# Attention queries of the later heads: computed plain, split once, and spread into the stack by transfers

## What was changed

The weights of the late query stage are no longer stacked: one product of plain weights gives the 128 channels of the 16 later heads (`q_hi`, `q_lo` hold their two parts), right after the first quad's queries. GpSimd clears the four later quads of `q_stack`, and twelve transfers on SyncE's queue copy the parts in, ahead of the twelve of the keys. In the first two steps maxima, turns, scores and low parts get other places, the banks of step 1's maxima are exchanged, and the low part (1, 2) moves from GpSimd to VectorE; in the prologue VectorE's `v 2` and `rows 2` change order.

```diff
--- before.py
+++ after.py
@@ -107,7 +107,7 @@
 
         ident16 = sb("ident16", [P, P], F16)
         wk_stack = sb("wk_stack", [P, NE, P], F32)
-        wq_stack = sb("wq_stack", [CG, MG, QUADS * P], F32)
+        wq_stack = sb("wq_stack", [CG, MG, P], F32)
         ones_sb = sb("ones_sb", [P, P], F32)
         half_pow = sb("half_pow", [P, HEADS], F32)
 
@@ -118,6 +118,7 @@
         aug = sb("aug", [P, 2, NT, W_ALL], F16)
         v_parts = sb("v_parts", [P, 2, NT, C + IP], F16)
         qT_sb = sb("qT_sb", [CG, MG, S], F32)
+        q_part = [sb(f"q_{part}", [P, S], F16) for part in ("hi", "lo")]
         ip_sq = sb("ip_sq", [P, NE, IP], F32)
         ip_rep = sb("ip_rep", [P, NE, HEADS * IP], F32)
         ip_n2 = sb("ip_n2", [P, IP], F32)
@@ -171,6 +172,7 @@
         ident_done = sem("ident_done")
         dve_init = sem("dve_init")
         wk_done, wq_done = sem("wk_done"), sem("wq_done")
+        q_zero = sem("q_zero")
         const_rows = sem("const_rows")
         squared = sem("squared")
         warm = sem("warm")
@@ -198,13 +200,13 @@
         def stages_of(text):
             return [tuple(int(w) if w.isdigit() else w for w in stage.split()) for stage in text.split(",")]
 
-        PE_ORDER = stages_of("""norms, k0 0, k1 0, k0 1, q 0, k0 2, m 0 0, m 0 1, k0 3, k1 1, m 0 2, m 0 3, v 0, turn 0, s 0, s 1, k1 2,
-            v 1, k1 3, v 2, s 2, v 3, s 3, v 4, q 1""")
-        ACT_ORDER = stages_of("""k0 0, k1 0, k0 1, q 0, k0 2, k0 3, rows 0, rows 1, k1 1, v 0, s 0, k1 2, s 1, v 1, k1 3, rows 2, v 2, s 2,
-            v 3, s 3, v 4, q 1, read 0""")
-        DVE_ORDER = stages_of("""norms, k0 0, k1 0, weights, k0 1, q 0, k0 2, m 0 0, m 0 1, k0 3, m 0 2, m 0 3, parts 0, k1 1, turned 0, v 0,
-            rows 1, k1 2, lo 0 0, v 1, k1 3, rows 2, v 2, lo 0 2, v 3, v 4, lo 0 3, m 1 0, q 1, m 1 1, m 1 2, m 1 3, parts 1, turned 1""")
-        POOL_ORDER = stages_of("""power, const 1, rest, const 2, unit, identity, scale 0, rows 0, const 3, const 4, lo 1, first 0, first 1,
+        PE_ORDER = stages_of("""norms, k0 0, k1 0, k0 1, q 0, q 1, k0 2, m 0 0, m 0 1, k0 3, k1 1, m 0 2, m 0 3, v 0, turn 0, s 0, s 1, k1 2,
+            v 1, k1 3, v 2, s 2, v 3, s 3, v 4""")
+        ACT_ORDER = stages_of("""k0 0, k1 0, k0 1, q 0, q 1, k0 2, k0 3, rows 0, rows 1, k1 1, v 0, s 0, k1 2, s 1, v 1, k1 3, rows 2, v 2, s 2,
+            v 3, s 3, v 4, read 0""")
+        DVE_ORDER = stages_of("""norms, k0 0, k1 0, weights, k0 1, q 0, q 1, k0 2, m 0 0, m 0 1, k0 3, m 0 2, m 0 3, parts 0, k1 1, turned 0, v 0,
+            rows 1, k1 2, lo 0 0, v 1, k1 3, v 2, rows 2, lo 0 2, v 3, v 4, lo 0 3, m 1 0, m 1 1, m 1 2, m 1 3, parts 1, turned 1""")
+        POOL_ORDER = stages_of("""power, const 1, const 2, unit, identity, scale 0, rows 0, const 3, const 4, lo 1, first 0, first 1,
             values 1""")
 
         def tally(order):
@@ -217,20 +219,20 @@
             for order in (PE_ORDER, ACT_ORDER, DVE_ORDER, POOL_ORDER))
 
 
-        BANKS = {("norms",): val_ps[1][:, 512 - IP:512], ("q", 0): sc_ps[0][:, 0, :], ("q", 1): val_ps[1]}
+        BANKS = {("norms",): val_ps[1][:, 512 - IP:512], ("q", 0): sc_ps[0][:, 0, :], ("q", 1): val_ps[1][:, 0:P]}
         BANKS.update({("k0", c): sc_ps[1][:, c % 2, :] for c in range(NCH)})
         BANKS.update({("k1", 0): val_ps[0], ("k1", 1): val_ps[1], ("k1", 2): val_ps[1], ("k1", 3): val_ps[1]})
         BANKS.update({("v", 0): val_ps[0], ("v", 1): max_ps[:, 1, :], ("v", 2): val_ps[0], ("v", 3): max_ps[:, 0, :],
                       ("v", 4): max_ps[:, 1, :]})
-        BANK_BEFORE = {("k0", 2): ("k0", 0), ("k0", 3): ("k0", 1), ("v", 0): ("k1", 0), ("k1", 1): ("norms",),
-                       ("v", 2): ("v", 0), ("k1", 2): ("k1", 1), ("v", 4): ("v", 1), ("k1", 3): ("k1", 2), ("q", 1): ("k1", 3)}
-        VALUES_AFTER = [("v", 2), ("q", 1)]
+        BANK_BEFORE = {("k0", 2): ("k0", 0), ("k0", 3): ("k0", 1), ("v", 0): ("k1", 0), ("q", 1): ("norms",), ("k1", 1): ("q", 1),
+                       ("v", 2): ("v", 0), ("k1", 2): ("k1", 1), ("v", 4): ("v", 1), ("k1", 3): ("k1", 2)}
+        VALUES_AFTER = [("v", 2), ("k1", NCH - 1)]
 
         def max_banks(m, c):
 
-            return sc_ps[0] if m < 2 and c % 2 == 1 else max_ps
-
-        MAX_AFTER = {(1, 0): ("v", 4)}
+            return sc_ps[0] if m < 2 and c % 2 != m else max_ps
+
+        MAX_AFTER = {(1, 1): ("v", 4)}
 
         V_PER = 3
         V_LAST = (NT + V_PER - 1) // V_PER - 1
@@ -253,7 +255,8 @@
             return [(P, s)] if s.stop < NT else [(P, slice(s.start, NT - 1)), (STACK, slice(NT - 1, NT))]
 
 
-        Q_QUADS = [slice(0, 1), slice(1, QUADS)]
+        FIRST_QUAD = slice(0, 1)
+        REST = slice(QUAD * DH, C)
 
 
         K_SIGN, K_LO, K_CONST, Q_SIGN, Q_LO, V_TAIL = (slice(i, i + 1) for i in range(6))
@@ -275,7 +278,7 @@
 
         def lo_on_pool(m, u):
 
-            return u == 1 or (m, u) == (1, 2)
+            return u == 1
 
         def lo_count(m, u):
 
@@ -347,13 +350,13 @@
                         work.append((lo_places[u], 4, "lo", n, u))
 
             if m == 0:
-                maximum(1, (0, 2, 4, 6), 10)
-                score(1, (12, 15, 18, 21), (18, 0, None, None))
-                maximum(2, (12, 15, 18, 21), None)
+                maximum(1, (0, 3, 5, 7), 13)
+                score(1, (14, 17, 20, 24), (17, 0, None, None))
+                maximum(2, (14, 17, 20, 24), None)
             elif m == 1:
-                work.extend([(4, 0, "turn", 2), (4, 1, "rows", 2), (2, 0, "lo", 1, 3)])
-                score(2, (5, 10, 15, 19), (12, 0, 24, None))
-                maximum(3, (5, 10, 15, 19), 24)
+                work.extend([(5, 0, "turn", 2), (5, 1, "rows", 2), (5, 4, "lo", 1, 2), (6, 4, "lo", 1, 3)])
+                score(2, (7, 11, 15, 19), (14, 0, 25, None))
+                maximum(3, (7, 11, 15, 19), 25)
             elif m + 1 < PAIRS:
                 score(m + 1, (1, 6, 11, 16), (7, 0, 20, 24))
                 if m == 2:
@@ -391,17 +394,24 @@
             for at in (0, 64):
                 sp.dma_start(c_rows[at:at + TAIL, NT - 1, :], ctx[T_TAIL:T, :]).then_inc(rows_in[2], 16)
 
-            def stack_rows(quad, r, part):
+            def stack_rows(stack, quad, r, part):
 
                 own = slice((quad - 1) * QUAD * DH, quad * QUAD * DH)
-                sp.dma_start(k_stack[r:P:KINDS, quad, 0:TK], part[own, :]).then_inc(quad_in[quad], 16)
+                sp.dma_start(stack[r:P:KINDS, quad, 0:part.shape[1]], part[own, :]).then_inc(quad_in[quad], 16)
+
+            sp.wait_ge(pro_act, ACT_AT["q", 1])
+            sp.wait_ge(pro_dve, DVE_AT["q", 1])
+            sp.wait_ge(q_zero, 1)
+            for quad in range(1, QUADS):
+                for r, part in ((0, q_part[0]), (1, q_part[0]), (2, q_part[1])):
+                    stack_rows(q_stack, quad, r, part)
 
             sp.wait_ge(pro_act, ACT_AT["k1", NCH - 1])
             sp.wait_ge(pro_dve, DVE_AT["k1", NCH - 1])
             for quad in range(1, QUADS):
                 sp.wait_ge(const_rows, quad)
                 for r, part in ((0, k_part[0]), (1, k_part[1]), (2, k_part[0])):
-                    stack_rows(quad, r, part)
+                    stack_rows(k_stack, quad, r, part)
             sp.dma_start(output_sb[:], output_in).then_inc(output_landed, 16)
             sp.dma_start(image_sb[:], image_in).then_inc(image_landed, 16)
             sp.dma_start(bout_sb[:], bout).then_inc(bout_landed, 16)
@@ -411,6 +421,7 @@
             nc.gpsimd.memset(c_rows[:, NT - 1, :], 0.0).then_inc(pool_init, 1)
 
             nc.gpsimd.memset(half_pow[:], -0.5)
+            nc.gpsimd.memset(q_stack[:, 1:QUADS, :], 0.0).then_inc(q_zero, 1)
             nc.gpsimd.memset(max_cols[:], 0.0)
             nc.gpsimd.memset(aug[:, 0, :, ONE0:ONE0 + 1], X_SCALE)
             nc.gpsimd.memset(aug[:, 1, :, ONE0:ONE0 + 1], 0.0)
@@ -423,15 +434,8 @@
             nc.gpsimd.memset(aug[32:TAIL, 0, NT - 1, ONE0:ONE0 + 1], X_SCALE).then_inc(pool_init, 1)
             pool.wait_ge(pool_init, 4)
             pool.wait_ge(first_landed, 16)
-            stack_weights(nc.gpsimd, wk_stack[:, 1, :], wk_first[:, 1, :], Q_QUADS[0]).then_inc(wk_done, 1)
+            stack_weights(nc.gpsimd, wk_stack[:, 1, :], wk_first[:, 1, :], FIRST_QUAD).then_inc(wk_done, 1)
             nc.gpsimd.tensor_tensor(ip_sq[:], ip_cols, ip_cols, ALU.mult).then_inc(squared, 1)
-
-            def rest():
-                pool.wait_ge(query_landed, 16)
-                pool.wait_ge(wq_done, 1)
-                for g in range(MG):
-                    last = stack_weights(nc.gpsimd, wq_stack[:, g, :], wq_plain[:, g, :], Q_QUADS[1])
-                last.then_inc(wq_done, 1)
 
             def image_norm():
                 pool.wait_ge(pro_dve, DVE_AT["norms",])
@@ -480,8 +484,6 @@
                     image_norm()
                 if name[0] == "const":
                     nc.gpsimd.memset(k_stack[:, name[1], :], -1.0 / S_SCALE).then_inc(const_rows, 1)
-                if name[0] == "rest":
```

(41 more changed lines are left out.)

## The computation

```python
q = heads(hidden_states @ W_q)
k_t = heads(text_ehs @ W_k)
v_t = heads(text_ehs @ W_v)
scores_t = jnp.einsum('bhsd,bhtd->bhst', q, k_t) * attn_scale
probs_t = jax.nn.softmax(scores_t, axis=-1)
text_out = jnp.einsum('bhst,bhtd->bhsd', probs_t, v_t)
k_ip, v_ip = heads(ip_ehs @ W_k_ip), heads(ip_ehs @ W_v_ip)
attn_scores = jnp.einsum('bhsd,bhnd->bhsn', q, k_ip) * attn_scale
qsem = _l2norm(jnp.einsum('bhst,bte->bhse', probs_t, text_ehs))
sem = jnp.einsum('bhse,bne->bhsn', qsem, _l2norm(ip_ehs))
probs_ip = jax.nn.softmax(attn_scores + SEM_SCALE * sem, axis=-1)
probs_ip = probs_ip * spatial_mask[None, None, :, None]
ip_out = jnp.einsum('bhsn,bhnd->bhsd', probs_ip, v_ip)
out = (text_out + ip_out) @ W_out + b_out + residual
```

## The kernel as it stood

| what | value |
|---|---|
| time, median of 3 runs | 151.56 us (151.56 to 151.93) |
| profiled execution: its time, span of its slowest core | 151.6 us, 149.8 us |
| spans of the eight cores | 147.6 to 149.8 us |
| busy: TensorE, VectorE, ScalarE, GpSimd | 142.1, 94.0, 88.3, 53.6 us |
| value products (L993, L994, L996) | 71.9, 71.4, 66.7 us in overlapping records |

### Profiler output for the unedited kernel

The page is one execution under the profiler, slowest core; times in us unless marked ns, Lnnn a source line. Parts: engine busy times, 40 slices in busy tenths (PEclk is TensorE's granted clock), DMA queues, the critical chain, the costliest instruction groups (busy, mean ns, idle before and its releaser), DMA issues.

```text
span 149.8 us, 3198 instructions; the slowest of 8 cores (147.6 to 149.8 us)
## 1 busy us (share of the span) xinstructions
PE 142.1 (95%) x1293; PEld 107.2 (72%) x1293; DVE 94.0 (63%) x175; ACT 88.3 (59%) x178; POOL 53.6 (36%) x63
## 2 busy tenths in 40 slices
PE   7599979999899999999999999999999999999992
PEld 7494457795576677777777787777777788788761
DVE  0114796698779478966864884776776655253752
ACT  3014559971197596875856948939938854920240
POOL 4515993542009561061151330520610610518110
PEclk9959999999999999999999999999999999999999
DMA  4899600066500000000000000000000000000000
GB/s 84 179 255 288 228 24 7 10 169 173 147 4 2 4 2 0 4 0 0 4 0 0 0 4 0 0 4 0 0 4 0 2 4 0 0 4 0 0 2 22
DMA packets 4845, 6.12 MB, mean 41 GB/s; under 512 B 835, under 2 KB 4238, under 8 KB 4830
## 3 DMA queue, kind: packets, MB, share of 16 engines
q1 hardware_dynamic: 4302, 5.47, 13.6%
q10 hardware_dynamic: 528, 0.44, 1.2%
HBM read 4.55 MB, written 0.08 MB: 31 GB/s over the span
## 4 chain that ended last, share of the span: by engine, by line
PE 78%; DVE 9%; DMA 4%; ACT 4%; POOL 2%; issue 1%; SPq 0%; DVEq 0%
PE val_ps L993 21%; PE val_ps L994 18%; PE val_ps L996 16%; DVE mx L709 5%; DMA cT_raw<-in_ctxT 4%; PE sc_ps L963 4%; PE max_ps L942 4%; PE val_ps L865 3%; PE max_ps L885 3%; POOL p_lo L296 2%; PE sc_ps L865 2%; ACT p L563 1%; PE val_ps L853 1%; PE val_ps L885 1%; ACT p_hi L565 1%
## 5 line engine op out<-in xcount | busy, mean ns | idle before, releaser
L993 PE MATMUL val_ps<-aug,p_hi 128*128 128x269 f16 (+1 forms) x260 | 71.9, 280 | 0.1
L994 PE MATMUL val_ps<-aug,p_hi 128*128 128x269 f16 (+1 forms) x260 | 71.4, 278 | 0.0
L996 PE MATMUL val_ps<-aug,p_lo 128*128 128x269 f16 x240 | 66.7, 278 | 0.0
L709 DVE TENSOR_REDUCE mx<-max_ps 128x2 f32<-128x800 f32 (+1 forms) x36 | 35.6, 990 | 21.1 <-PE max_ps L942 21.1
L563 ACT ACTIVATE p<-sc_ps 128x1024 f32<-128x1024 f32 (+1 forms) x40 | 34.9, 872 | 12.0 <-PE sc_ps L963 11.9
L565 ACT ACTIVATE p_hi<-sc_ps 128x1024 f16<-128x1024 f32 (+1 forms) x40 | 34.9, 872 | 0.0
L302 POOL COPY aug<-v_parts 128x208 f16<-128x208 f16 (+2 forms) x21 | 9.2, 440 | 65.3 <-PE val_ps L994 65.3
L993 PEld LDWEIGHTS val_ps<-aug,p_hi 128*128 128x128 f16 (+1 forms) x260 | 25.4, 98 | 8.9 <-issue 0.7
L994 PEld LDWEIGHTS val_ps<-aug,p_hi 128*128 128x128 f16 (+1 forms) x260 | 25.5, 98 | 3.6
L296 POOL TENSOR_TENSOR p_lo<-p,p_hi 128x1024 f16<-128x1024 f32 x11 | 24.6, 2242 | 7.9 <-ACT p_hi L565 7.9
L996 PEld LDWEIGHTS val_ps<-aug,p_lo 128*128 128x128 f16 x240 | 23.4, 98 | 4.2
(11 more groups left out here) (131 smaller groups left out, 133.1 us busy)
## 6 DMA issues: line engine op xcount, KB each, us to landing
c_rows<-in_ctx SPq DMA_DIRECT2D x3, 512.0 KB, 11.1
cT_raw<-in_ctxT SPq DMA_DIRECT2D x2, 416.0 KB, 8.5
k_stack<-k_hi SPq DMA_DIRECT2D x8, 103.8 KB, 2.4
cT_raw<-in_ctxT SPq DMA_DIRECT2D x2, 208.0 KB, 4.9
k_stack<-k_lo SPq DMA_DIRECT2D x4, 103.8 KB, 2.5
image_sb<-in_image SPq DMA_DIRECT2D x1, 400.5 KB, 3.6
cT_raw<-in_ctxT SPq DMA_DIRECT2D x1, 349.0 KB, 9.2
values_sb<-in_values SPq DMA_DIRECT2D x1, 228.0 KB, 10.0
```

The costliest lines, as they stand in the source:

```text
L709: nc.vector.tensor_reduce(mx[:, :, c], max_banks(m, c)[:, :, 0:n], AX.X, ALU.max).then_inc(max_free, 1)
L993: nc.tensor.matmul(acc, hi, x_hi, start=(s == 0), stop=False)
L994: last = nc.tensor.matmul(acc, hi, x_lo, start=False, stop=(s == NT - 1))
L996: nc.tensor.matmul(acc, p_lo[:, par, a, s, :], x_hi, start=False, stop=False)
```

## Forecast, written ahead of the run

TensorE was taken as the limit; -1.35 us net from the query products, -0.5 us of old waits and +0.7 us of new ones gave about -1.1 us, so 150.5 us, 149.8 to 151.4 in 8 of 10 cases.

## Measured

The edit saved 0.61% of the run time.

The changed kernel takes 150.66 us (median of 20 runs), the one before, run beside it, 151.62 us: 0.9939 of it, 95% interval 0.9922 to 0.9956. The forecast was 150.5 us. Some executions of every kernel here take about 20 us more, with a lower granted TensorE clock on several cores; the ratios leave them out. The profiled execution took 150.25 us with a span of 148.5 us on its slowest core (146.5 to 148.5 over the cores); TensorE was busy 142.0 us, VectorE 94.2, ScalarE 87.8, GpSimd 49.8, and the value products read 71.9, 71.4 and 66.7 us as before.

The account below looks back on a forecast made before the run.

Parts of the forecast that it names:

- TensorE is the limit, and the later steps keep their length: From 22 us on TensorE runs almost without a gap; each step of the ten pairs behind the change keeps its length.
- The late stage takes away its record's 1.95 us: Directly ahead of the first value product, sixteen matrix records of the late query stage go, saving 1.95 us.
- The early product costs 0.6 us on the way to the first scores: Four records between first queries and third block of keys delay row maxima and first scores; 0.6 us booked back.
- The two waits for the turned maxima, 1.0 us, stand in step 0, and 0.5 us of them comes back: In step 0 VectorE loses 0.75 us of queries and maxima turn later; about 0.5 of 1.0 us waiting returns.
- New waits of 0.7 us in steps 0 and 1: Later scores of step 1 against GpSimd's low part, and VectorE's new low part close to its use: 0.7 us added.
- The twelve transfers cost nothing: The twelve transfers have over ten microseconds until step 0 needs them, so they add no time.
- The strongest way to the other side, over 2 us of low-part waits,: In step 1 later scores hold TensorE at three low-part waits, over 2 us together: 152.1 us; slower had chance 0.09.

## Review

### Why the prediction was right

The main cause: TensorE, the limit almost throughout, lost the stacked late query product ahead of the first value product. With sixteen matrix records put back there the first value product came 1.51 us later, the whole stretch from the first query product to the end took 136.94 us instead of 135.78, and the time was 1.0049 of before (1.0009 to 1.009) instead of 0.9939. The new places and orders were needed to keep all of that gain, since the queries changed alone gave 1.000 (0.9978 to 1.0022) and the places changed alone 0.9993 (0.9964 to 1.0021); in the traces they were worth 0.48 and 0.28 us, and the whole change 1.00.

Point by point, with the times between marks of the traces:

- **TensorE is the limit, and the later steps keep their length.** Right. From the first value product to the last value columns it is 100.09 us before and 100.14 after, and the rest 15.83 and 15.84.
- **The late stage takes away its record's 1.95 us.** Right in kind, too large. It was worth 1.51 us: from the start of the last record of `v 4`, the prologue's last value stage, to the first value product it was 33.88 - 31.44 = 2.44 us before and 32.45 - 31.52 = 0.93 after. A record of sixteen matrices lasts from its first start to its modelled last end, and at both ends it overlaps its neighbours. At its end: the first value product began at 33.88 while it ended at 34.05, so from its own start at 32.10 to the next start it held only 1.78 us. At its head: it began while the `v 4` record still ran to 31.44 + 0.82 = 32.26. Without it, the first value product began only 0.11 us after the `v 4` record's end (31.52 + 0.82 = 32.34, then 32.45), with no wait that the profile shows. So `v 4` now holds 0.93 us from its start to the next one instead of 0.66, and 1.78 - 0.27 = 1.51.
- **The early product costs 0.6 us on the way to the first scores.** Right in kind, a little large: about 0.44 us (9.15 to 9.60), and a second copy of it added another 0.44 us. Its own record says 0.61 us, start to start it is 0.45. The two errors, 0.44 and 0.16 us, partly cancel: 1.35 us was forecast from this pair and 1.07 us measured.
- **The two waits for the turned maxima, 1.0 us, stand in step 0, and 0.5 us of them comes back.** Right in size, but the rows were misread: one of the two, 0.4 us, stands in the prologue, ahead of the first scores, and stayed. The one of step 0, 0.5 us, went. With the queries changed alone, so without VectorE's 0.75 us of query parts, it only fell to 0.3 us; with the places changed alone it went.
- **New waits of 0.7 us in steps 0 and 1.** They came to 1.0 us, and their place was partly another. TensorE waits 0.5 us for VectorE's low part, as forecast, and 0.5 us for VectorE's maxima, in two places, which was not foreseen: 0.3 us in step 0, whose bank it wants when VectorE has only just done the prologue's value parts (with the late records put back this one is gone), and 0.2 us in step 1, which is there with the places changed alone too. GpSimd's low part was feared as well, and there the delay vanished. Before, two value products stood 0.38 us apart there (47.97 and 48.35) instead of 0.12; GpSimd's first block took 3.20 us, when VectorE's low part (45.09 to 46.32 us) began together with it, and 2.13 us after, when VectorE's was over before (42.72 to 43.95 against 44.12). The balance of steps 0 and 1 and all that follows up to the last value columns was forecast as +0.2 us and is +0.05.
- **The twelve transfers cost nothing.** Right. SyncE's queue issued them between 14.5 and 25.4 us, and the first of the keys' transfers began 6.5 us after the first scores in both kernels (28.76 - 22.25 after, 28.70 - 22.18 before); TensorE waited for none.
- **The strongest way to the other side, over 2 us of low-part waits,** did not come: 0.5 us at one place.

Sum forecast -1.1 us, measured -0.96 us in the time and -1.00 us behind the first query product.

What the forecast did not say is how much the two halves need each other. With the queries changed alone TensorE stood 0.98 us for GpSimd's value columns, because VectorE did the parts of the context rows (`rows 2`) ahead of those of the values (`v 2`) that GpSimd copies. With that order mended but the old banks it stood 1.22 us for the bank that `v 4` holds, and the kernel was slower than before (1.0041, 1.0007 to 1.0074). In its trace it is the clock that makes it slower: five cores took 136.64 us from the first query product to the end, about as before (136.78), and the three on which TensorE's clock fell behind that wait 138.1 to 138.3. The value columns had been ready no earlier before (10.8 us after the first scores, as with the queries changed alone), and the bank only 0.4 us earlier (11.45 against 11.82 us), but the late query product covered that; the change had to move both to keep its gain. In the other direction, the new places are worth 0.28 us alone and the queries' pair 1.07 us, and together they bring 1.00: nearly all of the difference, 0.33 us, is what the earlier start loses to VectorE's maxima, since with the late records put back it takes 99.81 us instead of 100.14 from the first value product to the last value columns.

Where GpSimd was late, VectorE's instructions beside it mattered too. With the queries changed alone, GpSimd's copy of 144 value columns took 1.32 us (32.23 to 33.55) while VectorE's subtraction of two arrays ran (32.16 to 33.39), and 0.51 us in the changed kernel, where that subtraction came after the copy had begun and only the short end of `rows 2` ran beside it; the copy of 72 columns took 1.17 us beside VectorE's parts of `rows 2` and 0.24 us without. The Trainium skill, page "SBUF — State Buffer", section "SBUF: two separate sides", says that VectorE's instructions with two inputs from SBUF and GpSimd's reads take an exclusive lock in turn, the loser standing still for a whole instruction. The traces agree with that rule: the 1.32 us copy ended 0.16 us after the subtraction did. No run here moved one of these instructions alone.

### What to carry to other kernels

Price work taken off a busy TensorE from the end of its last neighbour to the start of its next, not by the length of its record. Here the record was 1.95 us long, from the neighbour's modelled end to the next start it was 33.88 - 32.26 = 1.62 us, and its removal gave 1.51. Work that is in the way of TensorE also covers the waits of others: before removing it, look at when each thing that the next product needs is ready, and move what would come late in the same change. An edit in two halves that each measure as nothing in the times can still be worth 0.6% together; the traces, read between marks, showed both halves.

### What the runs showed of the hardware

With the queries changed and VectorE's order mended, but the old banks, a wait of 1.22 us of TensorE, with 0.38 us of work in 1.60 us, was followed on three of eight cores, all of one die, by a granted clock of 0.50 (1.2 GHz) for the stretch from 34 to 36 us. On the other five it was not, with the same wait and about the same work (0.38 us on core 4, 0.45 on core 1). Why only these three is open. The value products started 0.22 us apart there instead of 0.12, and those cores took 102.6 us instead of 101.12 from the first value product to the last value columns: the wait cost 1.5 us more there than on the others. In the changed kernel no wait of TensorE from the first value product to 60 us was longer than 0.5 us on any core, and all eight kept the full clock from 32 to 140 us. A wait about as long need not cost the clock: ahead of its first query product core 4 of the changed kernel waited 1.2 us for a transfer and kept it.
